# A gated cross-attention block on eight cores: merged first loads, another pairing of heads, reordered programs

## What was changed

The heads of a unit are now stored in a row: the pairs that lie on one column of the weight tiles are heads n and n + 4 of a group of eight, so unit n of the fold holds heads 4n to 4n + 3. The first loads are merged: the four loads of Wq and Wk halves become two of 512 KB that each bring a half of both, and the two halves of group 0's tokens become one load. The wait before the mask's load is gone, and mask and rows go to ScalarE's queue. The first fold stands ahead of group 0's transposes, the warming matmuls are 15 + 2 instead of 18 + 3, and the T products wait unit by unit. The programs of TensorE, ScalarE, VectorE and GpSimd are reordered from there to the end, with the same operations.

```diff
-WARMING = 18
-KEPT_WARM = 3
+WARMING = 15
+KEPT_WARM = 2
         def of_unit(tile, n):
-            m = n // 2
-            return tile[:, :, :].rearrange("p (c e) d -> p e c d", e=2)[:, n % 2, 4 * m:4 * m + 4, :]
+            return tile[:, 4 * n:4 * (n + 1), :]
...
         def _(sp):
-            sp.dma_start(raw[0:DH, 0:GB, :], kv_in[0, 0:DH, :, :]).then_inc(raw_in[0], 16)
-            for n in range(2):
-                pairs = slice(NC // 2 * n, NC // 2 * (n + 1))
-                sp.dma_start(w_qk[:, 1, pairs, :], wkT[n]).then_inc(wqk_in[n], 16)
-            sp.wait_ge(wqk_in[0], 32)
-            sp.dma_start(mask_u8[:, :, :].rearrange("p b f -> p (b f)"),
-                         mask.partition_broadcast(P)).then_inc(mask_in, 16)
-            sp.dma_start(row[:, :, :], rows).then_inc(rows_in, 16)
+            sp.dma_start(raw[:, 0:GB, :], kv_in[0]).then_inc(raw_in[0], 16)
+            sp.dma_start(col[:, :], cols).then_inc(cols_in, 16)
+            sp.dma_start(w_qk[:, :, NC // 2:NC, :], wqkT[1]).then_inc(wqk_in[1], 16)
             sp.dma_start(raw[:, GB:2 * GB, :], kv_in[1]).then_inc(raw_in[1], 16)
...
             def t_first(p):
-                if p % 4 == 0:
-                    pe.wait_ge(a_lo_done, p // 2 + 2)
+                if p % 2 == 0:
+                    pe.wait_ge(a_lo_done, p // 2 + 1)
...
             def a_fold(m):
-                pe.wait_ge(wqk_in[m], 32)
+                pe.wait_ge(wqk_in[m], 16)
...
             pe.wait_ge(ones_done, 1)
-            keep_warm(18)
+            keep_warm(WARMING)
+            a_fold(0)
             kv_transposes(0)
-            a_fold(0)
+            keep_warm(2)
             a_fold(1)
-            keep_warm(3)
             t_first(0)
...
-            act.dma_start(raw[DH:P, 0:GB, :], kv_in[0, DH:P, :, :]).then_inc(raw_in[0], 16)
-            act.dma_start(col[:, :], cols).then_inc(cols_in, 16)
-            for n in range(2):
-                pairs = slice(NC // 2 * n, NC // 2 * (n + 1))
-                act.dma_start(w_qk[:, 0, pairs, :], wqT[n]).then_inc(wqk_in[n], 16)
+            act.dma_start(w_qk[:, :, 0:NC // 2, :], wqkT[0]).then_inc(wqk_in[0], 16)
+            act.dma_start(mask_u8[:, :, :].rearrange("p b f -> p (b f)"),
+                          mask.partition_broadcast(P)).then_inc(mask_in, 16)
+            act.dma_start(row[:, :, :], rows).then_inc(rows_in, 16)
             load_exp_table()
+            a_hi_part(0)
             latents(0)
-            a_hi_part(0)
+            context(0)
             a_hi_part(1)
             a_hi_part(2)
-            gates()
             a_hi_part(3)
-            context(0)
...
             standardise(0)
+            a_lo_part(0)
             lat_lo(0)
-            a_lo_part(0)
             a_lo_part(1)
...
     def by_pair_of_heads(w):
-        return np.ascontiguousarray(np.asarray(w).reshape(-1, P, D).transpose(1, 0, 2))
+        return np.ascontiguousarray(np.asarray(w).reshape(-1, 2, 4, P // 2, D).transpose(1, 3, 0, 2, 4).reshape(P, -1, D))
```

More of the change, by code:

```diff
@@ L574, in _ @@
             b_fold(0)
+            scores(0, 1)
             kv_transposes(1)
-            scores(0, 1)
             scores(1, 0)
             b_fold(1)
+            p_transposes(0, 0)
             t_beside(1, 0)
-            p_transposes(0, 0)
             scores(1, 1)
             t_beside(1, 1)
-            p_transposes(0, 1)
+            u_half(0, 0)
             scores(2, 0)
             t_beside(1, 2)
-            u_half(0, 0)
+            p_transposes(0, 1)
             scores(2, 1)
             t_beside(1, 3)
-            u_half(0, 1)
+            p_transposes(1, 0)
             scores(3, 0)
             t_beside(1, 4)
-            p_transposes(1, 0)
+            u_half(0, 1)
+            t_beside(1, 5)
             p_transposes(1, 1)
-            t_beside(1, 5)
+            kv_transposes(2)
             scores(3, 1)
+            t_beside(1, 6)
             u_half(1, 0)
-            t_beside(1, 6)
-            kv_transposes(2)
+            u_half(1, 1)
+            t_beside(1, 7)
             p_transposes(2, 0)
-            t_beside(1, 7)
             p_transposes(2, 1)
-            u_half(1, 1)
+            scores(4, 0)
             t_beside(2, 0)
-            scores(4, 0)
             u_half(2, 0)
+            scores(4, 1)
+            t_beside(2, 1)
             p_transposes(3, 0)
-            t_beside(2, 1)
-            scores(4, 1)
+            p_transposes(3, 1)
+            scores(5, 0)
             t_beside(2, 2)
             u_half(2, 1)
-            scores(5, 0)
-            p_transposes(3, 1)
-            u_half(3, 0)
             scores(5, 1)
@@ L616, in _ @@
             p_transposes(4, 0)
-            p_transposes(4, 1)
+            u_half(3, 0)
             scores(6, 0)
             t_beside(2, 4)
+            p_transposes(4, 1)
             u_half(3, 1)
+            y_quarter(0, 0)
+            t_beside(2, 5)
+            u_half(4, 0)
             scores(6, 1)
-            t_beside(2, 5)
-            y_quarter(0, 0)
+            u_half(4, 1)
             t_beside(2, 6)
             p_transposes(5, 0)
-            u_half(4, 0)
+            p_transposes(5, 1)
@@ L627, in _ @@
             scores(7, 0)
+            scores(7, 1)
             t_beside(2, 7)
-            p_transposes(5, 1)
-            u_half(4, 1)
-            scores(7, 1)
+            y_quarter(0, 1)
+            p_transposes(6, 0)
             kv_transposes(3)
-            y_quarter(0, 1)
+            u_half(5, 0)
             scores(8, 0)
-            p_transposes(6, 0)
+            scores(8, 1)
+            u_half(5, 1)
+            p_transposes(6, 1)
+            y_quarter(0, 2)
             t_beside(3, 0)
-            u_half(5, 0)
@@ L638, in _ @@
[L638 to L643, removed]
             u_half(6, 0)
             scores(9, 0)
-            y_quarter(0, 2)
+            t_beside(3, 1)
+            p_transposes(7, 0)
+            p_transposes(7, 1)
             u_half(6, 1)
+            t_beside(3, 2)
+            scores(9, 1)
             t_beside(3, 3)
-            scores(9, 1)
-            p_transposes(7, 1)
+            scores(10, 0)
@@ L651, in _ @@
+            t_beside(3, 4)
+            y_quarter(0, 3)
             p_transposes(8, 0)
+            t_beside(3, 5)
             u_half(7, 0)
-            t_beside(3, 4)
-            scores(10, 0)
-            u_half(7, 1)
[L656 to L660, removed]
+            scores(10, 1)
+            p_transposes(8, 1)
+            scores(11, 0)
+            p_transposes(9, 0)
+            y_transposes(0)
@@ L661, in _ @@
+            u_half(7, 1)
             u_half(8, 0)
-            scores(11, 0)
-            y_transposes(0)
-            y_quarter(1, 0)
             t_beside(3, 6)
             scores(11, 1)
+            y_quarter(1, 0)
+            p_transposes(9, 1)
+            p_transposes(10, 0)
             t_beside(3, 7)
             u_half(8, 1)
-            p_transposes(9, 1)
-            p_transposes(10, 0)
+            u_half(9, 0)
             scores(12, 0)
             y_quarter(1, 1)
-            u_half(9, 0)
+            u_half(9, 1)
@@ L674, in _ @@
+            p_transposes(10, 1)
+            u_half(10, 0)
             scores(12, 1)
-            p_transposes(10, 1)
-            x_transposes(0)
[L677 to L682, removed]
+            y_quarter(1, 2)
+            scores(13, 0)
+            p_transposes(11, 0)
+            u_half(10, 1)
+            p_transposes(11, 1)
+            x_transposes(0)
@@ L683, in _ @@
             scores(13, 1)
-            u_half(10, 1)
             y_quarter(1, 3)
+            u_half(11, 0)
+            y_transposes(1)
             scores(14, 0)
             p_transposes(12, 0)
-            u_half(11, 0)
             p_transposes(12, 1)
+            u_half(11, 1)
             scores(14, 1)
-            y_transposes(1)
-            u_half(11, 1)
             y_quarter(2, 0)
+            u_half(12, 0)
             scores(15, 0)
+            p_transposes(13, 0)
             y_quarter(2, 1)
@@ L884, in _ @@
             t_beside(1, 4)
+            u_hi_half(0, 0)
+            u_hi_half(0, 1)
             pt_hi_half(1, 0)
+            t_beside(1, 5)
             pt_hi_half(1, 1)
-            u_hi_half(0, 1)
-            t_beside(1, 5)
             exp_half(3, 0)
@@ L895, in _ @@
             pt_hi_half(2, 1)
+            exp_half(3, 1)
+            t_beside(2, 0)
+            exp_half(4, 0)
             u_hi_half(1, 1)
-            t_beside(2, 0)
-            exp_half(3, 1)
             u_hi_half(2, 0)
             t_beside(2, 1)
-            exp_half(4, 0)
+            exp_half(4, 1)
             pt_hi_half(3, 0)
-            exp_half(4, 1)
             t_beside(2, 2)
+            exp_half(5, 0)
             pt_hi_half(3, 1)
-            exp_half(5, 0)
+            t_beside(2, 3)
@@ L907, in _ @@
             u_hi_half(2, 1)
-            t_beside(2, 3)
-            exp_half(5, 1)
             u_hi_half(3, 0)
+            context(2)
```

(278 more changed lines are left out.)

73 lines of the change are left out of this document (28 added, 45 removed).

## What the kernel has to compute

```python
x1  = x + tanh(g_xattn) * attention(ctx, mask, layernorm(x))
out = x1 + tanh(g_ffn) * ffn(layernorm(x1))

# attention
xn, lat = layernorm(ctx) * gm + bm, layernorm(latents) * gl + bl
kv_input = concat([xn, lat])                    # 128 rows
q, k, v = lat @ Wq, kv_input @ Wk, kv_input @ Wv   # 16 heads of 64
alphas  = softmax(mask(q @ k.T / 8))
return (alphas @ v) @ Wo
# ffn
H = gelu((x @ U1) @ V1 + b1)
return (H @ U2) @ V2 + b2
```

## Where the time went without the edit

| | before |
|---|---|
| median of 3 runs | 147.13 us (146.87 to 147.41) |
| the profiled execution | 146.89 us |
| span of its slowest core (core 3) | 145.1 us |
| PE busy | 138.2 us (95%) |
| ACT busy | 114.5 us (79%) |
| DVE busy | 106.4 us (73%) |
| POOL busy | 68.3 us (47%) |

### Profiler output for the unedited kernel

The page is one execution under the profiler, slowest core; times in us unless marked ns, Lnnn a source line. Parts: engine busy times, 40 slices in busy tenths (PEclk is TensorE's granted clock), DMA queues, the critical chain, the costliest instruction groups (busy, mean ns, idle before and its releaser), DMA issues.

```text
span 145.1 us, 3137 instructions; the slowest of 8 cores (144.0 to 145.1 us)
## 1 busy us (share of the span) xinstructions
PE 138.2 (95%) x1069; PEld 123.3 (85%) x1069; DVE 106.4 (73%) x279; ACT 114.5 (79%) x400; POOL 68.3 (47%) x76
## 2 busy tenths in 40 slices
PE   6998999999999999999999999999999999999960
PEld 2377989989989999999999999999999999996630
DVE  1547799999898859678887587697979564656651
ACT  1256498999999999999999968968984893697820
POOL 1204144995802998849307995526333370143000
PEclk9999999999999999999999999999999999999997
DMA  3949900004000000000000000000000000000112
GB/s 84 249 138 315 273 10 5 5 0 145 0 0 0 5 0 2 0 5 0 0 5 0 2 2 2 5 0 0 0 5 0 0 0 5 2 0 0 36 37 76
DMA packets 3296, 5.11 MB, mean 35 GB/s; under 512 B 624, under 2 KB 1776, under 8 KB 3280
## 3 DMA queue, kind: packets, MB, share of 16 engines
q1 hardware_dynamic: 2768, 4.24, 10.0%
q10 hardware_dynamic: 512, 0.66, 1.5%
HBM read 4.38 MB, written 0.52 MB: 34 GB/s over the span
## 4 chain that ended last, share of the span: by engine, by line
PE 93%; DVE 2%; issue 1%; POOL 1%; ACT 0%; POOLq 0%; DVEq 0%
PE bank L376 20%; PE bank L317 15%; PE bank L319 14%; PE bank L318 14%; PE bank L421 10%; PE bank L459 5%; PE bank L557 5%; PE bank L324 2%; PE bank L529 2%; PE bank L339 1%; PE bank L515 1%; PE bank L502 1%; PE bank L410 1%; DVE a_lo L1060 1%; PE bank L477 1%
## 5 line engine op out<-in xcount | busy, mean ns | idle before, releaser
L789 ACT ACTIVATE probs<-bank,neg_max 128x128 f32<-128x128 f32 x128 | 46.2, 403 | 3.3 <-DVE neg_max L1085 3.3
L1428 POOL TENSOR_TENSOR probs<-probs,rsum 128x512 f32<-128x512 f32 x32 | 33.0, 1042 | 31.2 <-DVE rsum L1092 31.1
L376 PE MATMUL bank<-kvT,tT 128*128 128x128 f32 x256 | 33.7, 275 | 0.0
L376 PEld LDWEIGHTS bank<-kvT,tT 128*128 128x128 f32 x256 | 31.9, 191 | 2.1 <-ACT probs L789 0.7
L789 ACT ACTIVATION_READ_ACCUMULATOR probs<-bank,neg_max 128x1 f32 x128 | 31.0, 243 | 0.0
L1102 DVE TENSOR_TENSOR pt_lo<-bank,pt_hi 128x512 fp32r<-128x512 f32 x30 | 19.9, 683 | 4.0 <-ACT pt_hi L796 4.0
L1085 DVE TENSOR_REDUCE neg_max<-bank 128x4 f32<-128x512 f32 x32 | 21.9, 684 | 0.6
L770 ACT ACTIVATE tT<-bank 128x512 f32<-128x512 f32 x29 | 18.4, 634 | 3.9 <-PE bank L319 3.6
L796 ACT ACTIVATE pt_hi<-bank 128x512 fp32r<-128x512 f32 x30 | 17.7, 623 | 4.3 <-PE bank L421 3.0
L1080 DVE TENSOR_TENSOR bank<-bank,mask_add 128x256 f32<-128x256 f32 x32 | 13.7, 427 | 9.2 <-PE bank L376 8.9
L317 PE MATMUL bank<-latT_hi,a_hi 128*128 128x256 f32 x64 | 19.7, 308 | 0.4 <-DVE a_lo L1060 0.4
(11 more groups left out here) (104 smaller groups left out, 268.4 us busy)
## 6 DMA issues: line engine op xcount, KB each, us to landing
w_qk<-wkT SPq DMA_DIRECT2D x2, 256.0 KB, 4.4
w_qk<-wqT ACTq DMA_DIRECT2D x2, 256.0 KB, 5.6
w_vo<-wvT SPq DMA_DIRECT2D x1, 512.0 KB, 5.5
w_vo<-wo SPq DMA_DIRECT2D x1, 512.0 KB, 6.5
raw<-kv_in SPq DMA_DIRECT2D x1, 512.0 KB, 8.3
x<-x_in SPq DMA_DIRECT2D x1, 512.0 KB, 3.8
out<-raw SPq DMA_DIRECT2D x3, 128.0 KB, 1.8
raw<-kv_in SPq DMA_DIRECT2D x1, 256.0 KB, 3.9
```

Of the source, the lines that this page charges most:

```text
L376: mm = pe.matmul(sc_bank[h][:, n * P:(n + 1) * P], tT[:, g % 2, k, 2 * c:2 * c + 2, :].rearrange("p h q -> p (h q)"), kvT[:, g % 2, k, :], ...
L789: mm = act.activation(probs[:, e, c, :], sc_bank[h][:, n * P:(n + 1) * P], ACT.Exp, bias=neg_max[:, e, c:c + 1], accum_out=sums[:, e, c:c ...
L1428: pool.tensor_tensor(v, v, rsum[:, s % 2, HB * h:HB * (h + 1)].unsqueeze(2).to_broadcast([P, HB, KV]), ALU.mult).then_inc(probs_done, 1)
```

## On the chip

Run time went up by 3.0%.

| | before | after |
|---|---|---|
| median | 147.13 us (146.72 to 147.41, 5 runs) | 151.22 us (151.13 to 151.64, 5 runs) |
| ratio, 95% interval | | 1.0297 (1.0269 to 1.0325): slower |
| span of the slowest core in the profile | 145.1 us | 149.6 us |
| spans of all cores | 144.0 to 145.1 us | 143.8 to 149.6 us |

The account below looks back on a forecast made before the run. The prediction took the chain to the first T product as the bound, with TensorE never idle behind it. A 1.5 us earlier start, less 0.6 us for shared DMA, reordering zero, gave 0.9 us: 146.2 us, range 145.2 to 147.2.

Parts of the forecast that it names:

- Behind the first T product TensorE is never idle, so a shift of that product shifts the end by as much: After the first T product: TensorE always busy, so a microsecond saved before it moves the end by about one.
- The first fold moves off the path: Before the first T product: fold ahead of transposes, one a_lo unit needed instead of two; path 1.5 us earlier.
- The price of shared DMA is a delay of group 0's tokens by 0.5 to 1.0 us: At the first loads: tokens share engines with a 512 KB weight load, half to all of 1.0 us; 0.6 taken back.
- The T products start 0.9 us earlier: At the first T product: 1.5 us gained less 0.6 us for the tokens, from a start at 11.99.
- The reordering costs or gives nothing, within 0.7 us: Reordered engine programs: same products, only small gaps between them; taken as zero, error some 0.7 us.
- The strongest way to a slower end: Tokens over 1 us later, clock or fold held up, short waits between softmax stages: 147.8 us; chance of slower 0.15.

## Looking back

### Why the prediction was wrong

The main cause of the measured outcome: without the wait in SyncE's program, 2.1 MB of loads that are needed later are let loose beside the first 1.3 MB, the second half of Wq and Wk lands up to 5 us later on one core of each pair, and TensorE waits for it and then runs part of the T products at half clock. Taking that one wait out of the kernel before, and changing nothing else, gave 151.26 us, as slow as the whole change (151.22). Putting a wait for both weight halves back into the changed kernel, and the mask and rows behind it, gave 147.24 us, level with the kernel before.

Point by point:

- *Behind the first T product TensorE is never idle, so a shift of that product shifts the end by as much.* Right for the direction that happened. On the four cores at full clock, the stretch from first T product to end took 132.2 to 132.6 us, before 132.0 to 133.1. It did not hold the other way: with the wait back the product started at 10.2 to 11.2 us (before 11.8 to 12.3), and half of the cores gave that back in a wait of 1.2 to 1.4 us for Wo near 19 us. That limit lay just behind the old start, and on three cores it could be seen already: TensorE waited 0.3 to 0.7 us for Wo in the kernel before. The prediction had read its full TensorE from the window of 40 to 60 us of one core.
- *The first fold moves off the path.* Wrong in both halves. The second half still stood ahead of the first T product in TensorE's order, and became the path. The first half stood ahead of the transposes, and the prediction put that at nothing. One half takes 1.16 us and cannot start before its weights have landed; on the slowest core it ran from 8.06 and held the transposes until 9.16 (before 8.14), so that the latents were ready at 11.40 and not at 10.39.
- *The price of shared DMA is a delay of group 0's tokens by 0.5 to 1.0 us.* This is the main step that failed, and the loss came from it. It priced the competition for the load that was queued first, which landed no later at all (statistics began at 3.90 on the slowest core, before at 4.14), and not for the load that was queued last among those needed early. That one, the second half of Wq and Wk, was ready for TensorE at 10.2 to 13.7 us in the trace; with the wait put back it was in by 9.1 us at the latest. The delay of the tokens, 0.6 us in the sum, stands in no run: with the wait back too, the statistics began no more than 0.1 us later than on the same core before, and up to 0.8 us earlier.
- *The T products start 0.9 us earlier.* They started 3.7 us later on the slowest core (15.72 against 11.99): 3.5 us of wait for that load and 0.9 us for the fold's second half, 2.08 instead of 1.16 us at the lower clock, less some 0.6 us by which the order of work was earlier. With the wait back they started 0.8 to 1.8 us earlier, core by core, so 0.9 us came out there, but by luck: the tokens' 0.6 us did not come, and the transposes started 0.6 to 1.6 us after their rows were normalised (before 0.1 to 0.2), behind the first half of the fold.
- *The reordering costs or gives nothing, within 0.7 us.* Behind the first T product it held: see the 132.2 to 132.6 us above. The heads' new order was not run by itself, but it is part of the kernel that measured 147.24 us.
- *The strongest way to a slower end.* It named late tokens, a held fold and the clock. The clock and the held fold came, but from the weights that landed late and not from late tokens, and the 147.8 us it gave were 3.4 us short.

The clock is a second cost of the same wait. In the profile of the slowest core TensorE did next to nothing from 10.2 to 13.7 us, and the granted clock was 0.63 from 12 to 15 us and 0.54 from 15 to 20. With 12 more warming matmuls ahead of the wait, and the loads as they were, the clock stayed at 1.00 on one core through a wait of 2.1 us, and the median fell from 151.22 to 150.04 us, with all four runs below the five of the changed kernel. The two of them in which the slowest core kept its clock took 148.84 and 149.36 us, the other two 150.71 and 151.07.

Why does a load that is ahead in its queue suffer from those behind it? On the slowest core the windows add up to 2.31 MB moved when the second half had landed (12 + 482 + 266 + 122 + 358 + 560 KB by 12 us, and 1.66 us at 306 GB/s), while it and everything ahead of it or on the other queue is 1.6 MB. So some 0.7 MB of other bytes went through first, nearly all of them later loads: instruction loads are 0.19 MB in the whole run. The Trainium skill, "DMA: Bandwidth & Descriptors", section "Two DMAs through the same engine are not ordered", says that descriptors start in order within one queue of one engine, but nothing orders transfers across the 16 engines. These sums agree with it; on which of the engines the later loads ran ahead was not read.

That only one core of each pair was late also has its row: from 6 to 8 us core 2 moved 281 GB/s and its neighbour core 3 61, both with busy DMA engines (0.93 and 0.73). The Trainium skill, "HBM Reference", section "Specifications (TRN2)", says that the two cores of a domain share its bandwidth. The traces show that the two moved far from equal amounts, and not why: together they moved 342 GB/s in this window and 529 in the next, so a common limit is not shown to be the cause. How much of the delay is a core's own later loads and how much its neighbour's stays open: every experiment held back both.

### What to carry to other kernels

A wait that holds later loads back is a priority: before taking one out, list the bytes it keeps away from the last load of the critical group, and price that load, not the first. When work is moved ahead of something on the path, price it by its own length and by when its input lands: here a fold of 1.16 us held the transposes back. And when a start is pulled in by 1 us, look for the next arrival that had less than 1 us of slack, on every core and not only on the slowest.

### What the runs showed of the hardware

- Two small loads of 128 and 192 KB beside 1.3 MB of early ones cost 1.3 us of kernel time in the medians (148.58 against 147.24 us, with runs that overlap), part of it by the clock.
- Neighbouring cores did not move equal amounts: 281 and 61 GB/s from 6 to 8 us, then 350 and 179, each counted from its core's own first instruction.
- A pause of TensorE of 3.5 us was followed by 1.2 GHz for part of the next stretch. With 12 more warming matmuls, a pause of 2.1 us right behind them left the clock at 1.00 on one core, while on another core of the same run a pause of 2.2 us ahead of them was followed by 0.50.
